# A scratch tensor laid out by channel chunk, position and image, and its stores moved between queues

### What does this kernel compute?

```python
def conv_block(x):                       # x: (64, 14, 14, 512), normalised over channels
    u = silu(x @ Wu + bu)                # 1024 channels
    v = silu(x @ Wv + bv)                # 1024 channels
    a = rel_mlp(pos) * 0.999 ** dist     # (27, 27, 1024): one value per offset and channel
    y = irfft2(rfft2(v, 28 x 28) * rfft2(t(a), 28 x 28))[:14, :14]   # a convolution per channel
    return u * y @ Wo + bo
x = x + conv_block(ln_c(x))
x = x + haar_ffn(ln_t(x))
```

### Which lines change?

The scratch of v is [8 channel chunks, 196 positions, 64 images, 128 channels] in place of [12544 tokens, 1024 channels]. A load of v for one row of positions and images b0 to b1 reads for each partition (b1-b0) x 512 bytes in one run, where it read b1-b0 runs of 512 bytes. A store of a v tile writes 1,024 runs of 512 bytes, where it wrote 128 rows of 4 KB; it is cut where an image begins and further until it is four DMAs, in multiples of 16 rows where that goes. ScalarE's program in `values` is written out tile by tile, without a loop. It stores v only: the turned x is stored by SyncE's queue, after the load of x for the tile three later.

```diff
--- before.py
+++ after.py
@@ -377,6 +377,7 @@
         psV = [[ctx.enter_context(nc.psum_tensor(f"psVA{i}{n}", [P, 512], F32)) for n in range(2)] for i in range(2)]
         b_loaded, const_set = sem("bv_loaded"), sem("constA")
         WU_AFTER = 4
+        XT_LAG = 3
         WU_PARTS = EC
         wu_stage = env.xt.rearrange("p i c -> p (i c)").rearrange("p (k n) -> p k n", n=D)
         wu_staged, wu_hi, wu_lo = sem("wu_staged"), sem("wu_hi_done"), sem("wu_lo_done")
@@ -389,6 +390,20 @@
         PAIRS = TILES // 2
         v_cleared = sem("v_cleared")
         CLEARS = 8
+        STORES = 4
+
+        def rows_of(t):
+
+            j, s = divmod(t, 2)
+            cuts = [0] + [98 * b - P * j for b in range(IMAGES + 1) if 0 < 98 * b - P * j < P] + [P]
+            parts = list(zip(cuts[:-1], cuts[1:]))
+            while len(parts) < STORES:
+                a, b = max(parts, key=lambda q: ((q[1] - q[0]) % 16 > 0 and q[1] - q[0] > 16, q[1] - q[0]))
+                n = b - a
+                cut = a + (n // 16 * 16 if n > 16 and n % 16 else n // 2)
+                parts.remove((a, b))
+                parts += [(a, cut), (cut, b)]
+            return [(a, b, *divmod(2 * P * j + 2 * a + s, POS)) for a, b in sorted(parts)]
 
         def pairs_of(piece):
 
@@ -412,12 +427,18 @@
             def load(j, s, first):
                 sp.wait_ge(normed, 2 * j + s - 1)
                 sp.dma_start(x[s][:], pair_rows(d["x"], j, s)).then_inc(x_loaded[s], 16)
+                if not first:
+                    store_xt(2 * j + s - XT_LAG, (s + XT_LAG) % 2)
+
+            def store_xt(t, s):
+                sp.wait_ge(xt_ready, t + 1)
+                sp.dma_start(env.xt_dram[bass.ds(t, 1)].rearrange("o p c -> (o p) c"), xt[s][:]).then_inc(xt_stored[s], 16)
 
             def first_v(piece):
                 if piece == 0:
                     sp.wait_ge(v_cleared, CLEARS)
                 for s in range(2):
-                    sp.wait_ge(v_stored[s], 16 * pairs_of(piece))
+                    sp.wait_ge(v_stored[s], 16 * STORES * pairs_of(piece))
                 for kh in range(2):
                     load_v(sp, env, 0, 0, kh, *FIRST_PIECES[piece:piece + 2])
 
@@ -441,7 +462,10 @@
 
             sp.wait_ge(env.a_stored, 2 * 16 * DC)
             sp.wait_ge(env.w1_stored, 16 * LC * HID // 512)
-            done = 1
+            for s in range(2):
+                load(1, s, True)
+            store_xt(0, 0)
+            done = 2
             for i in range(2):
                 at = before_pair(i)
                 more_pairs(sp, load, done, at)
@@ -456,7 +480,11 @@
             more_pairs(sp, load, done + 6, before_pair(2))
             first_v(2)
             more_pairs(sp, load, before_pair(2), PAIRS)
+            for t in range(TILES - XT_LAG, TILES):
+                store_xt(t, t % 2)
             first_v(3)
+            for s in range(2):
+                sp.wait_ge(xt_stored[s], 16 * PAIRS)
 
         @block.gpsimd
         def _(pool):
@@ -522,7 +550,7 @@
                 t = 2 * j + s
                 dve.wait_ge(v_prod, t + 1)
                 if not first:
-                    dve.wait_ge(v_stored[s], 16 * j)
+                    dve.wait_ge(v_stored[s], 16 * STORES * j)
                 for n in range(2):
                     c = slice(n * 512, (n + 1) * 512)
                     nc.vector.tensor_tensor(v[s][:, c], psV[s][n][:], bvb[:, c], ALU.add).then_inc(v_pre, 1)
@@ -598,34 +626,28 @@
                     act.wait_ge(v_prod, t - 1)
                 nc.scalar.copy(xth[s][:], psT[s][:]).then_inc(hi_ready, 1)
 
-            def store_xt(j, s):
-                t = 2 * j + s
-                act.wait_ge(xt_ready, t + 1)
-                act.dma_start(env.xt_dram[bass.ds(t, 1)].rearrange("o p c -> (o p) c"), xt[s][:]).then_inc(xt_stored[s], 16)
-
-            def silu(j, s, first):
-                t = 2 * j + s
+            def silu(t):
                 act.wait_ge(v_pre, 2 * (t + 1))
-                nc.scalar.activation(v[s][:], v[s][:], ACT.Silu).then_inc(v_act, 1)
+                nc.scalar.activation(v[t % 2][:], v[t % 2][:], ACT.Silu).then_inc(v_act, 1)
+
+            def store_v(t):
                 act.wait_ge(v_act, t + 1)
-                act.dma_start(pair_rows(env.v_dram, j, s), v[s][:]).then_inc(v_stored[s], 16)
-
+                for a, b, image, pos in rows_of(t):
+                    dst = env.v_dram[:, pos:pos + 2 * (b - a) - 1:2, image, :].rearrange("k q c -> q k c")
+                    act.dma_start(dst, v[t % 2][a:b, :].rearrange("p (k c) -> p k c", c=VC)).then_inc(v_stored[t % 2], 16)
 
             act.wait_ge(const_set, 1)
             nc.scalar.activation(warm[:], minus_half[:], ACT.Silu)
+            for t in range(TILES):
+                high(t // 2, t % 2, t < 2)
+                if t >= 2:
+                    silu(t - 2)
+                    store_v(t - 2)
+            for t in range(TILES - 2, TILES):
+                silu(t)
+                store_v(t)
             for s in range(2):
-                high(0, s, True)
-                store_xt(0, s)
-            with act.Fori(1, PAIRS) as j:
-                for s in range(2):
-                    high(j, s, False)
-                    store_xt(j, s)
-                    silu(j - 1, s, False)
-            for s in range(2):
-                silu(PAIRS - 1, s, False)
-            for s in range(2):
-                act.wait_ge(v_stored[s], 16 * PAIRS)
-                act.wait_ge(xt_stored[s], 16 * PAIRS)
+                act.wait_ge(v_stored[s], 16 * STORES * PAIRS)
 
 
 def load_xt(sp, env, g, nt):
@@ -637,7 +659,7 @@
 
     for p in range(ROWS_HALF):
         row = (kh * ROWS_HALF + p) * SIDE
-        src = env.v_dram.rearrange("(b q) c -> q b c", q=POS)[row:row + SIDE, b0:b1, bass.ds((2 * j + s) * VC, VC)]
+        src = env.v_dram[bass.ds(2 * j + s, 1), row:row + SIDE, b0:b1, :].rearrange("o q b c -> (o q) b c")
         q.dma_start(env.v[s][p * PAD:p * PAD + SIDE, kh, b0:b1, :], src).then_inc(env.v_loaded[s], 16)
 
 
@@ -1275,7 +1297,7 @@
 def metaformer(nc, d):
     env = Env()
     env.a_dram = nc.dram_tensor("rel_kernel", [D, 2, A_ROW], F32).ap()
-    env.v_dram = nc.dram_tensor("v_scratch", [TOKENS, D], F32).ap()
+    env.v_dram = nc.dram_tensor("v_scratch", [D // VC, POS, IMAGES, VC], F32).ap()
     env.y_dram = nc.dram_tensor("y_scratch", [D, TOKENS], F32).ap()
     env.xt_dram = nc.dram_tensor("xt_scratch", [TILES, P, E], F32).ap()
     env.w1_dram = nc.dram_tensor("w1_scratch", [LL, HID], F32).ap()
```

### What does the profiler show before the change?

The page is one execution under the profiler, slowest core; times in us unless marked ns, Lnnn a source line. Parts: engine busy times, 40 slices in busy tenths (PEclk is TensorE's granted clock), DMA queues, the critical chain, the costliest instruction groups (busy, mean ns, idle before and its releaser), DMA issues.

```text
span 3118.3 us, 50606 instructions
## 1 busy us (share of the span) xinstructions
PE 2862.5 (92%) x17050; PEld 2435.9 (78%) x17050; DVE 1948.0 (62%) x3798; ACT 999.0 (32%) x1901; POOL 346.6 (11%) x303
## 2 busy tenths in 40 slices
PE   8999989999677777879999999999999999999998
PEld 6777877777566666767888888888888888888888
DVE  3466555565565656666666677666666776666674
ACT  5233333333111121232333333334333333333333
POOL 2021011010100000001111111111111111111110
PEclk9999999999888888989999999999999999999997
DMA  3344554655899999861212212211122212211220
GB/s 128 147 159 169 178 185 172 195 186 184 167 221 216 211 211 219 210 218 61 68 68 99 76 67 75 86 67 67 67 78 94 71 67 91 71 67 67 67 68 21
DMA packets 294996, 385.07 MB, mean 123 GB/s; under 512 B 21357, under 2 KB 191085, under 8 KB 294134
## 3 DMA queue, kind: packets, MB, share of 16 engines
q1 hardware_dynamic: 254774, 287.79, 33.5%
q10 hardware_dynamic: 40128, 96.02, 8.8%
HBM read 221.20 MB, written 162.53 MB: 123 GB/s over the span
## 4 chain that ended last, share of the span: by engine, by line
PE 40%; DVE 11%; issue 3%; POOL 1%; ACT 1%; DMA 1%; DVEq 0%; ACTq 0%; POOLq 0%
PE work L980 20%; PE acc L980 11%; PE ffn L980 9%; DVE zh L1217 3%; DVE u L1214 2%; DVE s L1163 2%; DVE r L1159 2%; POOL s L949 1%; DVE zl L1219 1%; ACT u L1101 1%; PE ffn L1005 0%; DMA x<-w_scratch 0%; DVE r L1165 0%; DMA x<-in_L_conv_Wo 0%; DMA x<-in_fc_wT 0%
## 5 line engine op out<-in xcount | busy, mean ns | idle before, releaser
L737 DVE STREAM_TRANSPOSE T<-A 128x672 f32<-128x672 f32 x448 | 346.9, 842 | 207.7 <-DMA A<-rel_kernel 194.1
L1101 ACT ACTIVATE u<-work,bu 128x512 f32<-128x512 f32 (+1 forms) x200 | 136.1, 681 | 842.3 <-PE work L980 839.9
L1249 DVE TENSOR_TENSOR hl<-hf,hh 128x256 fp32r<-128x256 f32 (+1 forms) x400 | 168.2, 421 | 326.1 <-ACT hh L1121 326.1
L980 PE MATMUL work<-xth,wu_hi 128*128 128x512 f32 (+1 forms) x800 | 314.0, 393 | 13.1 <-DVE xtl L1146 13.1
L980 PE MATMUL acc<-wo_hi,zh 128*128 128x512 f32 x784 | 314.3, 401 | 10.4 <-DVE zl L1219 10.4
L571 PE MATMUL psVA<-wv_hi,xthA 128*128 128x512 f32 x784 | 321.7, 410 | 0.0
L571 PE MATMUL psVA<-wv_lo,xthA 128*128 128x512 f32 x784 | 313.3, 400 | 0.0
L980 PE MATMUL work<-xtl,wu_hi 128*128 128x512 f32 (+1 forms) x800 | 313.1, 391 | 0.0
L980 PE MATMUL work<-xth,wu_lo 128*128 128x512 f32 (+1 forms) x800 | 313.1, 391 | 0.0
L571 PE MATMUL psVA<-wv_hi,xtlA 128*128 128x512 f32 x784 | 312.8, 399 | 0.0
L980 PE MATMUL acc<-wo_hi,zl 128*128 128x512 f32 x784 | 310.0, 395 | 0.0
(11 more groups left out here) (133 smaller groups left out, 5704.7 us busy)
## 6 DMA issues: line engine op xcount, KB each, us to landing
v_scratch<-vA ACTq DMA_DIRECT2D x98, 512.0 KB, 2.6
y_scratch<-yB SPq DMA_DIRECT2D x128, 392.0 KB, 6.9
y<-y_scratch SPq DMA_DIRECT2D x192, 256.0 KB, 5.0
xA<-in_x SPq DMA_DIRECT2D x98, 256.0 KB, 2.7
xt_scratch<-xtA ACTq DMA_DIRECT2D x98, 256.0 KB, 2.0
xt<-xt_scratch SPq DMA_DIRECT2D x24, 1024.0 KB, 7.0
x<-in_x SPq DMA_DIRECT2D x24, 1024.0 KB, 4.9
out<-r SPq DMA_DIRECT2D x24, 1024.0 KB, 5.0
```

The source lines that it names most:

```text
L737: tr = nc.vector.transpose(turned[:, :, jj], windows)
L980: mm = nc.tensor.matmul(out, a[p], b[q], start=(first and i == 0), stop=(last and i == 2))
L1101: nc.scalar.activation(u[:, m % 2, 0:n], work[m % 2][:, 0:n], ACT.Silu, bias=bu[:, m:m + 1]).then_inc(u_ready, 1)
L1249: nc.vector.tensor_tensor(hl[:, m % HR, 0:pairs], hf[:, m % 2, 0:pairs], hh[:, m % HR, 0:pairs].bitcast(F32), ALU.subtract).then_inc(hl_re ...
```

### How long did it take before?

| what | before |
|---|---|
| median of the timed runs | 3,117.34 us |
| the profiled execution, its own time | 3,120.13 us |
| its span in the profile | 3,118.3 us |
| TensorE busy | 2,862.5 us (92%) |
| VectorE busy | 1,948.0 us (62%) |
| ScalarE busy | 999.0 us (32%) |
| GpSimd busy | 346.6 us (11%) |
| moved by DMA | 385.07 MB in 294,996 packets, 123 GB/s |

### What was expected?

TensorE was taken to bound the projection and DMA the middle of the convolution. Saving 118 us over 56 chunks, less some 15 us for 14-row loads and 0 to 5 us in the projection, gave 3,016 us, range 2,975 to 3,062.

### Did it help?

Faster: a run takes 0.9% less time than it did.

The kernel takes 3,100.39 us after the change (median of seven runs, 3,090.30 to 3,101.56) against 3,123.65 us before beside it (seven runs, 3,115.70 to 3,139.28). The ratio is 0.991, 95% interval 0.989 to 0.9929: 22 to 34 us faster, some 28 (the two medians lie 23 us apart). The prediction was 3,016 us, or 101 us faster, and its range ended at 3,062. The profiled execution took 3,090.30 us, its span is 3,088.5 us.

What follows compares the result with a forecast made beforehand.

Steps and rivals of the forecast that it cites:

- the rate of the long runs: Convolution, loads of v: 367 GB/s in place of 187, so v takes 2.0 us of DMA a chunk, not 4.0.
- less DMA work becomes time at once: Convolution: a chunk goes from 8.9 us to 6.5 / 0.96 = 6.8 us, saving 118 us over 56 chunks.
- a discount: Convolution: some 15 us taken off the saving, as loads of only 14 rows may fall unevenly on 16 engines.
- the price in the projection: Projection: v stores in 512-byte pieces take 2.8 us, not 1.4; DMA share 0.49 to about 0.7; 0 to 5 us lost.
- The way to slower: Projection: slow short-piece stores make a tile 8 us, not 6.4, costing 157 us, for about 3,160 us; slower 0.05.
- stored a tile before its buffer is needed: Projection: the turned x is stored later than before, but still a tile before its buffer is needed.
- the bound at the end of the stage: Convolution: the other engines' own pace of 6.4 us a chunk, seen without v loads, would cap the saving near 140 us.

### Why was the prediction wrong?

**The main cause.** The long runs gave 28 us and not 101 mainly because size was only one part of what held the reads of v back. The other part is how the rows of one load are spread: in the kernel before and after, a load writes 14 adjacent partitions from 14 adjacent rows. With loads of 16 rows, the same bytes and the same packets, the kernel took 3,112.9 us when a load wrote 16 adjacent partitions and 3,060.1 us when it wrote every seventh of 112. With the old layout, its 512-byte pieces and nothing of the change, spreading the rows, with 14% more bytes, gave 3,068.2 us against 3,130.9 us, and the median piece went from 45 to 27 ns. The change left the loads adjacent, and gave 28 us.

The Trainium skill, SBUF — State Buffer, section "Door 1: The DMA port swizzle (why `[64,N]` ≈ `[32,N]`)", states that DMA bandwidth depends on how many of 16 ports the partitions reach, and that four neighbouring partitions share one. By its table, 14 adjacent partitions in a row of 16 reach four ports, every seventh of 112 reaches 14 or 15. The two pairs of runs agree with that rule; they don't show the ports themselves.

Not separated: the spread also changes which rows in HBM are read together. That distance alone does it is unlikely: with partitions adjacent, rows 32 and 33 KB apart were equally slow, while spread rows 28 KB apart, in the old layout, were fast. No run spreads the partitions and keeps the rows adjacent. Nor is the spread the whole of the shortfall: with it the kernel still took 3,060 us, and v ran at 295 GB/s and not at 367.

**Wrong: the rate of the long runs.** The prediction took 367 GB/s for v in the new layout, from a stage whose transfers fill all 128 partitions, so that v falls from 4.0 to 2.0 us of DMA a chunk. Measured, it fell from 4.5 to 3.4 us, at 235 GB/s. This is the mis-sized term: 1.1 us a chunk saved in place of 2.0.

**Wrong: less DMA work becomes time at once.** The prediction divided the new sum by the old share of 0.96. The share fell to 0.91 (from 1.00 over the same 400 us), and a chunk got shorter by 0.4 us, from 8.7 to 8.3, not by 1.1. Over the 56 chunks that load v that is 22 us, beside the 20.6 us by which the stage shrank. VectorE still waited for A, which took 5.9 us to land after and 5.6 before. Where the adjacent rows were spread, A's landing fell from 6.0 to 3.6 us and the chunk from 8.7 to 7.8 us. With one load of 112 rows A took 5.9 us and a chunk 8.5 us, at the same share of 0.91 as the changed kernel; with one such load in the old layout a chunk took 8.5 us too, at a share of 1.00. So the mean share does not set the pace. A's landing goes with it where it moves by 2 us; between 5.2 and 6.0 us it does not order the kernels, whose chunks take 8.3 to 8.7 us. What sets those small differences is not shown.

**Wrong: the reason given for a discount.** 15 us were taken off because 14 rows may fall unevenly on 16 engines. The Trainium skill, DMA: Bandwidth & Descriptors, section "Why a DMA increments its semaphore by 16 and not by 1", states that the number of engines is the largest up to 16 that divides the slowest dimensions, so 14 here. Loads of 16 adjacent rows raised the DMA share from 0.91 to 0.94, and the kernel was slower than the changed one, 3,112.9 against 3,100.4 us, with 14% more bytes; v ran at 231 against 235 GB/s. The idle engines were not what the loads lacked.

**Right in its size, wrong in a step: the price in the projection.** The DMA share was forecast to go from 0.49 to about 0.7 and no more than 5 us to be lost. The share went to 0.66, TensorE stayed busy for 98.40 of 100 us in mid stage, and the convolution began 8.3 us earlier than before. ScalarE's four issues took 0.42 us each in the median, 1.7 us a tile, as estimated, and its busy time did not move. The way to slower, with stores so slow that a tile takes 8 us, did not come. But the turned x was said to be stored a tile before its buffer is needed, and three times it was not: behind 14 loads of v on the same queue the store landed late, and ScalarE waited 24.8 us in all, which the kernel before never did. The convolution still began earlier, as three waits of VectorE for x, 16.7 us in the kernel before, are gone in the one after; that this is what made up for the price is argued, not shown by a run. With spread loads of v the new projection let the convolution begin 9.5 us later than the old one, with one large load 12.9 us later: there the price is above the 5 us that were forecast.

**Never reached: the bound at the end of the stage.** Without v loads a chunk took 6.4 us before; in the kernel after it is 6.0 us (35 transposes in 30 us), at a share of 0.69. With v loads the fastest kernel took 7.8 us a chunk, so whether the other engines would stop at 6.4 us was not put to the test.

**What was ruled out.** A pitch of 33 KB in place of 32 KB between the rows in HBM gave 3,098.4 us, no difference. One v load in place of seven cut SyncE's issue time for v to 1.6 us and gave 3,084.4 us, slower than seven spread loads. Why it was slower is not settled. What the change as a whole is worth depends on the loads: 28 us faster with 14 adjacent rows, 8 us faster with 16 spread ones, 12 us slower with one load of 112. In the convolution alone it saved 20.6 and 16.5 us and nothing; the later start of the convolution made the last two worse.

### What carries over to other kernels?

Before making runs longer to speed up a load, look at which partitions and rows one transfer takes: a rate measured on transfers over all 128 partitions did not carry over to one that fills 14 neighbours, and changing the order of the same rows brought more than longer runs. When the DMA share falls and the time does not, look at the time from issue to landing of the transfer that ends the waits; the mean share did not tell it. And when a store moves to another engine's queue, look at what stands ahead of it there: a burst of 14 loads cost the engine that needed the buffer up to 9.8 us at a time.

### What did the runs show of the hardware?

- Packets of the same size to the same memory took 45 ns or 27 ns in the median (512 bytes), 684 or 558 ns (10,752 bytes), by whether the rows of one load were 14 or 16 adjacent ones or every seventh.
- With the rows spread, packets of 512 bytes ran at 247 GB/s over 16 engines (44.0 MB in 178.3 us) and packets of 10 to 11 KB at 295 (44.0 MB in 149.2 us): twenty times the size, a fifth more rate.
- The spread sped up others' transfers too: y stores landed in 5.5 us in place of 9.3, loads of A in 3.6 in place of 6.0, at a DMA share that was lower (0.90 against 0.94) while more was moved (254 against 235 GB/s).
